# Turning normalised rows with transposing DMAs instead of TensorE in a gated attention and feed-forward kernel

**Profile.** One profiled execution on the slowest core, in us unless ns is written; L12 is line 12 of the kernel. 1 busy time (PEld: TensorE's weight loads), 2 busy tenths in 40 slices (PEclk: granted clock), 3 DMA queues, 4 the chain that ended last, 5 costly groups with the idle time before them and its releaser, 6 DMA issues.

```text
span 323.4 us, 3839 instructions
## 1 busy us (share of the span) xinstructions
PE 313.6 (97%) x1498; PEld 175.8 (54%) x1498; DVE 178.7 (55%) x301; ACT 149.6 (46%) x227; POOL 53.2 (16%) x50
## 2 busy tenths in 40 slices
PE   7999999979999999999999999999999999999992
PEld 6788888867744454444445544444544444444441
DVE  2789999959775667327534423554433244231354
ACT  4797483995555465432245433223634323132440
POOL 1255717161000000006010000421000014000012
PEclk9999999999999999999999999999999999999998
DMA  7904930300555350000300000030000003000003
GB/s 276 417 23 171 411 136 0 130 0 2 195 197 195 108 185 2 0 0 2 130 0 2 0 0 1 2 130 0 2 0 0 2 1 130 2 0 0 0 4 134
DMA packets 5061, 24.16 MB, mean 75 GB/s; under 512 B 688, under 2 KB 944, under 8 KB 3632
## 3 DMA queue, kind: packets, MB, share of 16 engines
q1 hardware_dynamic: 4752, 23.35, 19.0%
q10 hardware_dynamic: 288, 0.52, 0.4%
HBM read 19.67 MB, written 4.19 MB: 74 GB/s over the span
## 4 chain that ended last, share of the span: by engine, by line
PE 91%; ACT 4%; DMA 1%; DVE 1%; issue 1%
PE sc L328 47%; PE slot L333 23%; PE slot L317 10%; PE slot L272 2%; PE slot L294 2%; PE sc L294 2%; DMA craw<-ctxT 1%; PE sc L288 1%; PE sc L290 1%; PE sc L289 1%; PE sc L272 1%; ACT work L475 1%; ACT xn L504 1%; ACT work L480 1%; ACT rows L559 1%
## 5 line engine op out<-in xcount | busy, mean ns | idle before, releaser
L328 PE MATMUL sc<-rows,W 128*128 128x512 f16 x704 | 158.8, 379 | 1.8 <-issue 1.8
L328 PEld LDWEIGHTS sc<-rows,W 128*128 128x128 f16 x704 | 68.7, 98 | 82.8 <-issue 2.2
L333 PE MATMUL slot<-W,hid 128*128 128x512 f16 x346 | 81.5, 379 | 0.0
L785 DVE SCALAR_TENSOR_TENSOR work<-sc,usc,craw 128x512 f32<-128x512 f32 x44 | 33.0, 751 | 87.5 <-ACT craw L568 87.5
L568 ACT ACTIVATE craw<-sc,usc 128x512 f32<-128x512 f32 x44 | 30.2, 686 | 96.0 <-PE sc L328 96.0
L333 PEld LDWEIGHTS slot<-W,hid 128*128 128x128 f16 x346 | 33.8, 98 | 41.1 <-DVE hid L790 0.5
L790 DVE TENSOR_TENSOR hid<-work,hid 128x512 f16<-128x512 f32 x44 | 33.5, 761 | 29.9 <-ACT hid L572 29.9
L572 ACT ACTIVATE hid<-work 128x512 f16<-128x512 f32 x44 | 27.7, 630 | 39.2 <-DVE work L785 38.5
L317 PE MATMUL slot<-mixT,xs 128*128 128x512 f32 x192 | 45.3, 392 | 0.0
L960 POOL TENSOR_TENSOR xraw<-X,xraw 128x512 f32<-128x512 f32 x14 | 17.4, 1268 | 153.9 <-DVE xraw L841 153.9
L317 PEld LDWEIGHTS slot<-mixT,xs 128*128 128x128 f32 x192 | 35.6, 188 | 7.1
(11 more groups left out here) (88 smaller groups left out, 210.5 us busy)
## 6 DMA issues: line engine op xcount, KB each, us to landing
wraw<-wu SPq DMA_DIRECT2D x11, 768.0 KB, 4.4
xraw<-xT SPq DMA_DIRECT2D x4, 1024.0 KB, 4.9
X<-x SPq DMA_DIRECT2D x4, 1024.0 KB, 10.2
out<-xraw SPq DMA_DIRECT2D x3, 1024.0 KB, 3.9
craw<-ctxT SPq DMA_DIRECT2D x3, 512.0 KB, 6.0
out<-xraw SPq DMA_DIRECT2D x3, 256.0 KB, 2.4
craw<-ctxT ACTq DMA_DIRECT2D x2, 256.0 KB, 4.3
work<-wqk SPq DMA_DIRECT2D x1, 256.0 KB, 4.0
```

Of the source, the lines that this page charges most:

```text
L328: last = MM(sc[:, 2 * s + m, :], gate_up_weight(i % NU, m, k), rows16[:, buf, ap, k, :], start=(k == 0 and ap == HI), stop=(k == T - 1 and ...
L333: return MM(slot[:, t, :], hid16[:, hp, i % T, t * P:(t + 1) * P], down_weight(i), start=(i == 0 and hp == HI), stop=(i == stop and hp == LO))
L785: V.scalar_tensor_tensor(out=hid[:, n % 2, :], in0=sc[:, 2 * s + UP, :], scalar=usc[:, UP, u % NU:u % NU + 1], in1=silu_out[:, s, :], op0= ...
```

**Old kernel.**

| what | value |
|---|---|
| time, median of three runs | 325.13 us (325.05 to 325.15) |
| the profiled execution's own time | 325.47 us |
| its span, first to last instruction | 323.4 us |
| TensorE matmul busy | 313.6 us, 97% of the span |
| VectorE, ScalarE, GpSimd busy | 178.7, 149.6, 53.2 us |
| granted TensorE clock, mean | 0.997 of full speed |
| gate and up matmuls (L328), 704 | 158.8 us |
| down matmuls (L333), 346 | 81.5 us |
| silu (L568), one | 686 ns |
| hidden product (L785), one | 751 ns |
| hidden high piece (L572), one | 630 ns |
| hidden low piece (L790), one | 761 ns |

**Computes.**

```python
def xattn(rows, ctx, Wq, bq, Wk, bk):                 # rows 4x512x512, ctx 4x512x256
    query = jnp.einsum('bnc,dc->bnd', ctx, Wq) + bq   # d = 128
    key = jnp.einsum('bnc,dc->bnd', ctx, Wk) + bk
    attention = jax.nn.softmax(jnp.einsum('bnd,bmd->bnm', query, key), axis=-1)
    return jnp.einsum('bln,bmn->blm', rows, attention)

def ffn(rows, gate_w, up_w, down_w, gate_s, up_s, down_s):   # gate_w, up_w 1408x512, down_w 512x1408, all -1, 0 or 1
    g = jnp.einsum('th,ih->ti', rows, gate_w) * gate_s
    u = jnp.einsum('th,ih->ti', rows, up_w) * up_s
    return jnp.einsum('ti,hi->th', jax.nn.silu(g) * u, down_w) * down_s

x = x + jnp.tanh(g_xattn) * xattn(layernorm(x), ctx, ...)
x = x + jnp.tanh(g_ffn) * ffn(layernorm(x), ...)
```

**Modification.** TensorE no longer turns the normalised rows. ScalarE scales `xn` and writes the high 16-bit piece, VectorE writes the low piece, both in SBUF and unturned, into `pieces`, and SyncE issues transposing DMAs from `pieces` to `rows16`: four for each batch, of 256 KB each, the high and the low piece of each half. `pieces` lies on bytes of `qk_mem`. The turning events between units are gone. For batch 0 the norms come before the second half of the turned attention of batch 2, their shift is worked out at the end of the attention round before, and the pieces follow the exponentials. For batches 2 and 3 ScalarE's norms and high pieces both follow unit 4 and VectorE's low pieces follow unit 5; for batch 1 the low pieces follow unit 2 of batch 0, and its DMAs stand in SyncE's program behind the load of weight unit 6. In the last batch the adds of tiles 1 and 2 are VectorE's, and the flag is made between the first two scalings of that batch instead of in batch 1.

```diff
@@ -28,16 +28,11 @@
-EVENTS = [("unit", 1), ("unit", 2), ("unit", 3), ("unit", 4), ("unit", 5), ("turn", (0, 1)),
-          ("unit", 6), ("turn", (2,)), ("unit", 7), ("turn", (3,)), ("unit", 8), ("unit", 9), ("unit", 10),
-          ("unit", NU)]
...
 HALVES = (slice(0, S // 2), slice(S // 2, S))
...
 STATS_AFTER, NORM_AFTER, SHIFT_AFTER = 2, 4, 7
-FLAG_BATCH, FLAG_TURN = 1, (2,)
+
+TURN = 2 * 2 * DMA
@@ -57,9 +52,12 @@
         xs = sb("xs", [P, 2, T, S], f32r)
-        rows16 = sb("rows16", [P, 2, 2, T, S], f16)
+        rows16 = sb("rows16", [P, 2, 2, T, T, P], f16)
         hid16 = sb("hid16", [P, 2, T, S], f16)
+        qk_at = nc.sbuf_base
         qk_mem = sb("qk_mem", [P, 2 * 2 * 2 * S], f32r)
+
+        pieces = nc.alloc_sbuf_tensor_at("pieces", [P, 2, T, S], f16, offset=qk_at)
         csp1 = sb("csp1", [P, 2, CT, S], f32r)
@@ -155,9 +153,9 @@
-        def events(b):
-            for j, (kind, what) in enumerate(LAST_EVENTS if b == B - 1 else EVENTS):
-                yield kind, what, b * NE + 1 + j, (1 + j) % 2
+        def units(b):
+            for i in range(1, NU if b == B - 1 else NU + 1):
+                yield i, b * NU + i, (b * NU + i) % 2
@@ -187,6 +185,16 @@
+
+            def turn_rows(b):
+                if b > 1:
+                    sp.wait_ge(slot_ready, (b - 1) * NU)
+                for h in range(2):
+                    t = slice(2 * h, 2 * h + 2)
+                    for piece, done in ((HI, rows_hi), (LO, rows_lo)):
+                        sp.wait_ge(done, 2 * b + h + 1)
+                        sp.dma_start(rows16[:, (b + 1) % 2, piece, t, :, :].rearrange("p t k l -> p (t k) l"),
+                                     pieces[:, piece, t, :].rearrange("p t n -> p (t n)"), transpose=True).then_inc(rows_in, DMA)
@@ -204,22 +212,28 @@
             load_xt(3)
+            turn_rows(0)
             for u in range(2, NU):
                 load_weights(u)
+                if u == 6:
+                    turn_rows(1)
...
                 sp.dma_start(out[b], scaled[:, :, :].rearrange("p t n -> p (t n)")).then_inc(y_out, DMA)
+                if b + 2 < B:
+                    turn_rows(b + 2)
...
                 b = B - 1
...
                     sp.dma_start(out[b][:, (T - 1) * S + half.start:(T - 1) * S + half.stop],
@@ -325,7 +339,7 @@
                         for ap in (HI, LO):
-                            last = MM(sc[:, 2 * s + m, :], gate_up_weight(i % NU, m, k), rows16[:, buf, ap, k, :],
+                            last = MM(sc[:, 2 * s + m, :], gate_up_weight(i % NU, m, k), rows16[:, buf, ap, :, k, :],
                                       start=(k == 0 and ap == HI), stop=(k == T - 1 and ap == LO))
@@ -363,6 +377,9 @@
                         last.then_inc(bank_done, 1)
+                    if (t, i) == (0, z):
+                        pe.wait_ge(odd_summed, 1)
+                        MM(sc[0:1, 0, 0:1], oddp[:, 0:1], ones[:, 0:1], start=True, stop=True).then_inc(odd_total, 1)
                 for n, half in enumerate(HALVES):
@@ -384,8 +401,7 @@
                 else:
...
+                    pe.wait_ge(rows_in, TURN)
                     gate_up(0, 0, 0)
@@ -396,33 +412,16 @@
                     MM(sc[:, 2, 0:1], ones[:, :], prod_sum[:, 0:1], start=True, stop=True).then_inc(bound_total, 1)
-                if b == 2:
-                    pe.wait_ge(exp_done, B * T)
-                    pe.wait_ge(normed, T)
-                    for k in range(T):
-                        last = turn(sc[:, k, :], xn, k)
-                        if k % 2:
-                            last.then_inc(turned2, 1)
                 mix(b, (3,))
             for b in range(B):
-                for kind, what, e, s in events(b):
+                for i, e, s in units(b):
                     if e >= 2:
                         pe.wait_ge(slot_free, e - 1)
-                    if kind == "unit":
-                        if what == NU:
-                            pe.wait_ge(next_hi, (b + 1) * NTURN)
-                        gate_up(b, what, s)
-                        for i in downs_after(b, what):
-                            down(b, i)
-                    else:
-                        for n, k in enumerate(what):
-                            if k == 0:
-                                pe.wait_ge(normed, (b + 2) * T)
-                            last = turn(sc[:, 2 * s + n, :], xn, k)
-                        last.then_inc(slot_ready, 1)
-                        if b == FLAG_BATCH and what == FLAG_TURN:
-                            pe.wait_ge(odd_summed, 1)
-                            MM(sc[0:1, 2 * s + 1, 0:1], oddp[:, 0:1], ones[:, 0:1], start=True, stop=True).then_inc(odd_total, 1)
+                    if i == NU:
+                        pe.wait_ge(rows_in, (b + 2) * TURN)
+                    gate_up(b, i, s)
+                    for d in downs_after(b, i):
+                        down(b, d)
             last_downs(B - 1)
@@ -498,10 +497,17 @@
                 act.wait_ge(shift2_ready, b + 1)
-                if b == 1:
-                    act.wait_ge(turned2, 2)
+                if b > 0:
+                    act.wait_ge(rows_lo, 2 * b)
                 for t in range(T):
...
+
+            def norm_hi(b):
+                if b > 0:
+                    act.wait_ge(rows_in, b * TURN)
+                for h in range(2):
+                    act.wait_ge(normed, b * T + 2 * h + 2)
+                    A(pieces[:, HI, 2 * h:2 * h + 2, :], xn[:, 2 * h:2 * h + 2, :], ACT.Copy, scale=ROWS).then_inc(rows_hi, 1)
@@ -536,11 +542,13 @@
                     context_hi(3)
+                if b == 2:
+                    norm(0)
                 turned_hi_half(b, 1)
...
                 if b == 2:
-                    norm(0)
+                    norm_hi(0)
                 if b > 0:
@@ -553,10 +561,6 @@
                 x_hi(b + 1, 2)
-                if b == 2:
-                    for h in range(2):
-                        act.wait_ge(turned2, h + 1)
-                        A(rows16[:, 1, HI, 2 * h:2 * h + 2, :], sc[:, 2 * h:2 * h + 2, :], ACT.Copy, scale=ROWS).then_inc(first_hi, 1)
                 x_hi(b + 1, 3)
@@ -574,25 +578,22 @@
             norm(1)
+            norm_hi(1)
             weights_hi(2)
...
             for b in range(B):
-                for kind, what, e, s in events(b):
-                    if kind == "unit":
...
-                    else:
-                        act.wait_ge(slot_ready, e + 1)
-                        k, n = what[0], len(what)
-                        A(rows16[:, b % 2, HI, k:k + n, :], sc[:, 2 * s:2 * s + n, :], ACT.Copy, scale=ROWS).then_inc(next_hi, 1)
+                for i, e, s in units(b):
+                    silu(e, i, s)
+                    hidden_hi(e, i, e)
+                    if b == 0 and i + AHEAD < NU:
+                        weights_hi(i + AHEAD)
+                    if i == NORM_AFTER and 0 < b < B - 1:
+                        norm(b + 1)
+                        norm_hi(b + 1)
+                    if SHIFT_AFTER <= i < SHIFT_AFTER + T:
+                        shift(b, i - SHIFT_AFTER)
@@ -688,6 +689,12 @@
+
+            def norm_lo(b):
+                for h in range(2):
+                    dve.wait_ge(rows_hi, 2 * b + h + 1)
+                    V.scalar_tensor_tensor(out=pieces[:, LO, 2 * h:2 * h + 2, :], in0=xn[:, 2 * h:2 * h + 2, :], scalar=ROWS,
+                                           in1=pieces[:, HI, 2 * h:2 * h + 2, :], op0=ALU.mult, op1=ALU.subtract).then_inc(rows_lo, 1)
@@ -721,8 +728,6 @@
                 turned_lo_half(b, 0)
-                if b == 2:
-                    shift2(0)
                 for t in range(T):
@@ -748,22 +753,17 @@
                     row_stats2(0)
+                    variance2(0)
+                if b == 2:
+                    norm_lo(0)
                 x1(b, 2)
...
                     V.tensor_scalar(bound[:, 0:1], sc[:, 2, 0:1], TINY, None, ALU.max).then_inc(bound_kept, 1)
-                if b < 2:
-                    mix_scale(b + 1)
+                mix_scale(b + 1)
+                x1(b, 3)
                 if b == 1:
-                    variance2(0)
-                if b == 2:
-                    for h in range(2):
-                        dve.wait_ge(first_hi, h + 1)
-                        V.scalar_tensor_tensor(out=rows16[:, 1, LO, 2 * h:2 * h + 2, :], in0=sc[:, 2 * h:2 * h + 2, :], scalar=ROWS,
-                                               in1=rows16[:, 1, HI, 2 * h:2 * h + 2, :],
-                                               op0=ALU.mult, op1=ALU.subtract).then_inc(first_lo, 1)
-                    mix_scale(b + 1)
-                x1(b, 3)
+                    shift2(0)
             turned_lo_half(B - 1, 0)
@@ -802,35 +802,26 @@
                 last = b == B - 1
-                turns = 0
...
-                    if kind == "unit":
-                        if n >= 2:
-                            dve.wait_ge(hid_lo, n - 1)
...
-                    else:
```

(85 more changed lines are left out.)

**Forecast.** TensorE, 97% busy, was taken to bound the kernel where the change acts. The terms 5.2 + 1.0 - 1.8 + 0.3 = 4.7 us gave 320.4 us, with a range of 317.8 to 325.5 us.

**Outcome.** The kernel now needs 0.57% less time.

The changed kernel took 323.25 us, median of nine executions (321.02 to 324.89), against 325.15 us for the kernel before (nine executions, 325.03 to 325.35): a ratio of 0.9943, 95% interval 0.9918 to 0.9967. It is faster by 1.9 us where 4.7 us were forecast, and its executions lie nearly 4 us apart where those of before lie within 0.3 us.

A forecast was written before the change was run, and what follows sets the result against it.

The forecast's parts named there:

- Turns of the later batches: Feed-forward part: turning matmuls leave TensorE's chain of waits, 0.87, 0.44 and 0.44 us a batch, giving back 5.2 us.
- The wait at unit 5: Feed-forward batches 1 and 2: TensorE waits for a low piece delayed by norms and high pieces, costing 0.9 us twice.
- The first batch: Ahead of the first gate and up: last low piece's DMA lands near 71 us, so it starts about 1 us sooner.
- The tail: End of the kernel: VectorE's adds no longer meet GpSimd's, gaining perhaps 0.3 us.
- The strongest counter-case, slow transposes: First batch's transposing DMAs: at 10 us each, gate and up 25 us late, about 345 us; at 5 us, 330 us.

**Why the prediction was right in direction and wrong in size.**

The prediction said 320.4 us, 4.7 us faster; the kernel took 323.25 us, 1.9 us faster. The main cause of the shortfall is the wait for the first batch's turned rows, and the drop of TensorE's clock in it. In the traced execution, the slowest of nine, TensorE idles 3.92 us ahead of the first gate and up instead of 1.76 us, its granted clock drops from 1.00 to 0.50, and the 16 matmuls behind the idle take 6.25 us instead of 3.61 us.

- **Turns of the later batches, forecast +5.2 us: right.** In the chain the turns had 0.87, 0.44 and 0.44 us for each of three batches. From the second gate and up to the last three units the changed kernel needs 208.38 us instead of 212.69 us. That is 5.25 us of turns and 0.23 us around the flag's matmul, less 1.16 us of the new wait. With batch 0 alone back on TensorE the kernel was 4.1 us faster than before (ratio 0.9882).

- **The wait at unit 5, forecast -1.8 us: the mechanism held, the size was 1.2 us.** ScalarE's two high pieces, 1.99 us in all, delay the silu of unit 5, and the down product waits: gate and up starts 5.75 instead of 5.18 us after the one ahead of it, twice. I priced the wait at 0.9 us instead of about 0.6, because I let the hidden low piece end at 235.3 us. My own terms give 235.0 us (norms from 227.08 us on for 2.93 us, high pieces for 2 us, then 3 us), and in the changed kernel the piece ended at 234.84 us. With the high pieces moved behind unit 5 and the low pieces behind unit 6 the wait was gone, and the time fell by 1.3 us.

- **The first batch, forecast +1.0 us: this step failed, it was 3.3 us of loss.** It failed twice. First, I let the first gate and up start at 71 us, from a low piece ready near 67 us and 4.0 us for a plain load; the piece was ready at 67.77 us, SyncE spent 1.34 us on the issue and the data landed 3.17 us later, so the start was at 72.53 us, 1.5 us late. Second, I put the drop of the clock at nothing. The forecast start of 71 us already held an idle longer than the 1.76 us of before, as TensorE's work ahead of it got 1.9 us shorter by the turns taken out, and would have ended near 68 us: about 3 us. I priced that idle by its length and didn't ask what it does to the clock. That cost 2.6 us in this execution, more than the late start.

- **That the idle lowers the clock, and not the new DMAs, is shown from both sides.** With 14 matmuls whose result nobody reads put in the wait, the same DMAs, and gate and up starting at 72.81 us, the idle was 0.94 us and the 16 matmuls took 3.63 us; the time fell by 0.4% or 1.3 us by the ratios, which is less than the 2.3 us that this trace gives, and the intervals overlap. With one more wait in the kernel before, which has no transposing DMA, the idle grew to 4.39 us, the matmuls took 6.19 us, and the time rose by 5.2 us, of which the later start is about 2.9. With the low pieces made earlier the idle was 1.20 us, the clock stayed at 1.00, and the kernel took 320.2 us (ratio 0.9825), inside the range of the forecast. In the first matmuls the traces show the clock at 0.50 behind 4.39 us of idle and at 1.00 behind 0.94, 1.20 and 1.76 us.

- **The tail, forecast +0.3 us: wrong, it lost 0.5 us.** VectorE's add of tile 2 did fall from 1.37 to 0.69 us, as no add of GpSimd's runs beside it any more (the last ended at 315.46 us, 1.19 us ahead of it). But the add of tile 1, now also VectorE's, took 1.21 us beside GpSimd's add of tile 0, and the flag's matmul takes 0.12 us of TensorE. From the last three units to VectorE's last add it is 0.10 us longer. Another 0.44 us comes behind that add: the slower of the last two stores landed 3.5 us after its issue instead of 3.1 us. In the five further traces with the new tail this was 3.3 to 3.6 us, and 3.1 us in the other trace with the old one. Why it lands later isn't shown.

- **The strongest counter-case, slow transposes, didn't come.** They landed in 3.0 us at the least, 3.2 us in the median and 7.0 us at the most from their issue; TensorE waited for none but those of the first batch, and for no weight load.

The ledger of the traced execution: -3.27 us at the first batch, +4.31 us in the feed-forward part, -0.10 and -0.44 us at the end, 0.5 us gained. The median execution gained 1.9 us. A second traced execution, 1.0 us faster than the first, had nearly the same low clock (6.06 us for the 16 matmuls) and a start 0.65 us earlier. The nine executions suggest that the clock has a part in their scatter: the mean granted clock is 0.995 in the fastest (321.02 us), 0.992 in the next (322.84 us) and 0.985 in the slowest (324.89 us). But in five further ones 0.985 stands beside the shortest time, 323.91 us. So what moves the executions against each other stays open, and how much of the 2.6 us the median execution paid isn't shown.

**What to carry to other kernels.**

When work is taken off the busiest engine right ahead of a point where it waits for data, the time doesn't shrink there: the idle grows, here from 1.76 to 3.92 us. Work out the idle that a forecast implies, compare it with idle stretches of the trace that kept the clock, and price the matmuls behind it at the lower level of this trace as well if it is longer; here 16 matmuls at 0.50 cost 2.6 us more. Idles of 0.94, 1.20 and 1.76 us kept the clock at 1.00, and behind idles of 3.87, 3.92 and 4.39 us it was 0.50; nothing between was measured. Then look for the last producer of the awaited data: one pair of instructions moved ahead of statistics that nobody needed yet was worth more than the whole change.

**What the runs showed of the hardware.**

- In the changed kernel's trace the 128x512 matmuls of gate and up start 0.43 us apart at a clock of 0.50, and 0.216 us apart at 1.00 (16 in 3.45 us in the chain). At the slower pace they went on for about 5 us: they began at 72.53 us, the stretch from 77.0 to 77.5 us still shows 0.50, and the one from 78.0 us on shows 1.00.
- In the same trace a transposing DMA of 256 KB within SBUF held SyncE for 1.32 us (median of 16; 1.23 to 2.04) and landed in 3.2 us (median; 3.0 to 7.0), where the plain load of 256 KB landed in 4.0 us in the kernel before. The first four moved 1.05 MB in 4,224 packets, all under 512 bytes, and TensorE's matmuls beside a later one kept their pace (16 in 3.62 us from 173.32 us on, while the first of the next batch's four was under way, and 16 in 3.62 us from 168.14 us on, with none under way).
- VectorE's add of a 128x512 tile took 0.69 us alone (changed kernel, from 316.65 us on), and 1.21 us (changed kernel, from 314.80 us on) and 1.37 us (kernel before, from 316.91 us on) when GpSimd added during part of it.
